# Attention with 32 f32r rows a head and maxima turned by matmul, beside 96 bf16 rows and maxima placed by DMA

## Chip, core and metric

One core of one Trainium2 chip runs the whole program. The metric is the device time of one execution in microseconds (us); times are medians of several runs.

## What is computed

Eight sequences of 256 tokens with 128 channels go through a gated attention block and a gated expert block. The attention has 16 heads of 8 channels and two softmaxes: a causal one over the sequence itself and one over a context of 256 rows.

```python
x = x + tanh(g_xattn[0]) * xattn(layernorm(x), ctx_512, ...)
x = x + tanh(g_ffn[0]) * ffn(layernorm(x), w1, w2, router_w)
# xattn
att = einsum('bhqd,bhkd->bhqk', q, k) * scale              # causal mask, then softmax, times v
attc = einsum('bhqd,bhkd->bhqk', qc, kc) * scale           # q from x, k and v from ctx_512
y = softmax(att) @ v + softmax(attc) @ vc
return y @ Wp + bp
# ffn: top 2 of 8 experts
out = einsum('tei,ehi,te->th', up * silu(gate), w2, combine)
```

## The kernel before

The work of the eight sequences ("batches") is a loop over `b`, then the experts run in four chunks of 512 tokens (`pe_chunk` and its likes); the batch loop is batch 0, a hardware loop of three times two batches, and batch 7. A batch has eight steps `s` of four heads each: even steps are causal attention, odd steps are context attention (`attn, h0 = group(s)`). Each engine runs its own program in the order in which the code is written, and semaphores join them: `pe_batch`, `dve_batch`, `act_batch`, `pool_batch` and `sp_batch` are these orders, with `j` for the head of a step.

Scores keep fp32 accuracy out of bf16 parts. A head's q and k are split in three bf16 parts each, and the stacks `qstack` and `kstack` hold 96 rows a head: the part pairs whose products count, one below the other. The parts (`part`) are written to DRAM (`sp_parts_out`, Q and QC three times) and read back in stacked order (`sp_stack`).

Each head's scores are made twice. `pe_scores` makes the plain ones with queries on the partitions, in `bank_a` (two banks), three steps ahead (`LEAD`), with the causal mask added by a matmul of `mask_qk` and `identb`. `dve_max` reduces them to row maxima, POOL splits those in three bf16 parts (`pool_split_max`), PE turns them (`pe_turn_max`), ACT copies them (`act_copy_max`) and issues a DMA that writes them as rows 96 to 98 of `qstack` (`act_place_max`). `pe_shifted` then makes the scores again with keys on the partitions, in `bank_b` (two banks), with the maxima taken off by those three rows and rows of ones in `kstack`. ACT takes exp out of the bank (`act_exp`), POOL clears what lies above the diagonal (`pool_clear`), and `pe_weigh` multiplies `probs` with the values and a column of ones (`vext`, fp32), four heads at a time on four column tiles of 32 in `bank_o`, in two halves by key tile. ACT copies `bank_o` (`act_copy_out`), PE turns it (`pe_turn_out`), DVE divides by the sums (`dve_norm_out`). At the end of a batch `pe_turn_y` and `pe_project` follow, and `dve_residual`; they run in the first steps of the next batch.

In `pe_batch` PE goes head by head: the shifted scores of a head, then the plain scores of one head three steps ahead, and between heads a half of a weighing or one piece of the next batch's front (`pe_front`: q, k, qc, kc and the values out of the normalised x, `FRONT_SLOTS`). `front_dve` and `front_mid` are the splits of those in parts.

```python
                for j in range(GH):
                    next(shift)
                    if ahead:
                        next(ahead)
                        next(ahead)
                    if j == 0 and s == 2 and not first:
                        pe_project(pe, b - 1)

                    if weigh and (j in (1, 2) if s % 2 else j in (0, 1)):
                        next(weigh)
```

## Time and profile before

| | us |
|---|---|
| median of 3 runs | 539.52 (536.8 to 541.25) |
| the profiled execution | 535.49 |
| its span, first to last instruction | 533.3 |
| PE busy in the span | 461.7 (87%), 3440 matmuls |
| DVE busy | 360.9 (68%) |
| ACT busy | 281.2 (53%) |
| POOL busy | 265.1 (50%) |
| mean granted clock of PE | 0.952 of 2.4 GHz |

PE is TensorE's matmuls, PEld its weight loads, which overlap them; DVE is VectorE, ACT ScalarE, POOL GpSimd, SP and SPq the queue that issues most DMAs. "L671" is line 671 of the kernel. The duration of one matmul counts until its result is out, so matmuls that follow each other overlap in these rows, and what one costs in a stream is the distance between starts. The same holds in a smaller measure for the other engines.
### The profile page before, as it was taken

What the parts mean: (1) busy time and instruction counts of PE and PEld (TensorE: products, weight loads), DVE (VectorE), ACT (ScalarE), POOL (GpSimd) and SP (SyncE); (2) the same over time, 40 slices, a digit from 0 to 9 for tenths busy, and PEclk for the clock granted to TensorE, in tenths of its full rate; (3) what the DMA queues carried; (4) which work ended last, traced back from release to release, by engine and by line L of the source; (5) the groups of instructions that cost most, each with busy time, mean ns of one, the idle gap of its engine ahead of it and who ended that gap; (6) DMA issues with size and microseconds to landing.
All of it is one profiled execution on the core that took longest, in us unless ns stands there. A gap on an engine that the chain in (4) does not pass through costs nothing.

```text
span 533.3 us, 12277 instructions
## 1 busy us (share of the span) xinstructions
PE 461.7 (87%) x3440; PEld 286.1 (54%) x3440; DVE 360.9 (68%) x882; ACT 281.2 (53%) x587; POOL 265.1 (50%) x595
## 2 busy tenths in 40 slices
PE   1338959979969889989879979988899999999997
PEld 1215525535535445645445645645577777777774
DVE  6426737857847577857666856974978778777664
ACT  1203745756746466856555756774354454454543
POOL 4703534544524454634544545580555555555552
PEclk9999987988979799989898999998999999999999
DMA  4660751561561182371280381000000000000000
GB/s 136 166 164 4 192 112 32 142 165 33 152 154 33 46 224 56 108 202 32 69 220 19 105 215 36 3 4 1 0 2 0 21 1 0 20 0 0 21 1 20
DMA packets 33656, 38.81 MB, mean 73 GB/s; under 512 B 2886, under 2 KB 29766, under 8 KB 31302
## 3 DMA queue, kind: packets, MB, share of 16 engines
q1 hardware_dynamic: 32652, 37.93, 27.0%
q10 hardware_dynamic: 960, 0.39, 0.3%
q8 instruction: 16, 0.26, 0.2%
q14 instruction: 28, 0.23, 0.1%
HBM read 24.29 MB, written 13.63 MB: 71 GB/s over the span
## 4 chain that ended last, share of the span: by engine, by line
PE 66%; DMA 14%; DVE 6%; issue 6%; POOL 3%; ACT 2%; SPq 2%; DVEq 0%; POOLq 0%; PEld 0%; ACTq 0%; PEldq 0%
PE psum L329 15%; PE psum L671 9%; PE psum L307 9%; DMA qstack<-mrows 9%; PE psum L649 4%; PE psum L736 3%; DMA parts<-part 3%; PE psum L650 3%; PE psum L623 3%; PE psum L646 3%; DMA kstack<-parts 2%; PE psum L698 2%; PE psum L627 2%; PE psum L685 2%; PE psum L350 2%
## 5 line engine op out<-in xcount | busy, mean ns | idle before, releaser
L918 ACT ACTIVATE probs<-psum 128x384 f32<-128x384 f32 (+1 forms) x256 | 136.8, 545 | 89.4 <-PE psum L650 53.8
L591 POOL TENSOR_TENSOR y_lo<-y,y_hi 128x512 fp32r<-128x512 f32 x63 | 81.9, 1300 | 78.9 <-ACT y_hi L549 78.8
L822 DVE TENSOR_REDUCE rowmax<-psum 128x2 f32<-128x512 f32 x128 | 85.2, 687 | 29.3 <-PE psum L628 28.5
L671 PE MATMUL psum<-probs,vext 128*32 128x256 f32 (+1 forms) x1024 | 81.1, 392 | 1.6 <-POOL probs L1033 1.1
L556 ACT ACTIVATE silu<-psum 128x512 f32<-128x512 f32 x64 | 38.2, 597 | 67.9 <-PE psum L329 67.4
L819 DVE TENSOR_REDUCE rowmax<-psum 128x1 f32<-128x128 f32 x128 | 36.7, 287 | 50.5 <-PE psum L624 49.8
L1033 POOL TENSOR_SCALAR_AFFINE_SELECT probs<-probs 128x256 f32<-128x256 f32 x128 | 52.0, 420 | 31.9 <-ACT probs L918 31.5
L500 DVE TENSOR_TENSOR gated<-silu,psum 128x512 f32<-128x512 f32 x64 | 43.9, 686 | 33.4 <-PE psum L329 31.1
L1011 POOL TENSOR_SCALAR negmax<-rowmax 128x8 f32<-128x8 f32 x64 | 15.0, 234 | 87.7 <-DVE rowmax L820 78.3
L329 PE MATMUL psum<-x_hi,w_hi 128*128 128x512 f32 (+1 forms) x128 | 52.6, 411 | 0.9 <-DVE gated L500 0.7
L649 PE MATMUL psum<-qstack,kstack 99*128 99x256 bf16 x128 | 38.3, 300 | 17.2 <-DMA qstack<-mrows 17.2
L820 DVE TENSOR_REDUCE rowmax<-psum 128x1 f32<-128x256 f32 x128 | 52.9, 413 | 0.0
L329 PE MATMUL psum<-x_hi,w_lo 128*128 128x512 f32 (+1 forms) x128 | 50.8, 397 | 0.0
L329 PE MATMUL psum<-x_lo,w_hi 128*128 128x512 f32 (+1 forms) x128 | 50.8, 397 | 0.0
L505 DVE TENSOR_TENSOR y<-gated,psum 128x512 f32<-128x512 f32 x64 | 44.0, 687 | 4.7 <-DVE gated L500 2.7
L549 ACT CAST y_hi<-y 128x512 fp32r<-128x512 f32 x64 | 39.2, 612 | 12.4 <-DVE y L505 12.4
L646 PE MATMUL psum<-qstack,kstack 99*128 99x256 bf16 x128 | 37.2, 292 | 6.9 <-DMA qstack<-mrows 6.9
L627 PE MATMUL psum<-kstack,qstack 96*128 96x256 bf16 x128 | 37.3, 291 | 5.9 <-DMA kstack<-parts 4.8
L621 PE MATMUL psum<-kstack,qstack 96*128 96x128 bf16 x128 | 30.8, 241 | 12.7 <-DMA kstack<-parts 12.2
L623 PE MATMUL psum<-kstack,qstack 96*128 96x256 bf16 x128 | 38.8, 303 | 0.0
L650 PE MATMUL psum<-qstack,kstack 99*128 99x256 bf16 x128 | 37.9, 297 | 0.0
L945 ACT COPY mrows<-psum 12x256 bf16<-12x256 bf16 x64 | 22.8, 356 | 28.0 <-PE psum L685 27.8
(131 smaller groups left out, 956.2 us busy)
## 6 DMA issues: line engine op xcount, KB each, us to landing
parts<-part SPq DMA_DIRECT2D x64, 192.0 KB, 2.8
qstack<-parts SPq DMA_DIRECT2D x16, 576.0 KB
kstack<-parts SPq DMA_DIRECT2D x48, 192.0 KB
w_stage<-w12t SPq DMA_DIRECT2D x8, 384.0 KB, 3.3
qstack<-mrows ACTq DMA_DIRECT2D x64, 6.0 KB
x_all<-x SPq DMA_DIRECT2D x1, 896.0 KB, 6.5
out<-x_all SPq DMA_DIRECT2D x3, 256.0 KB, 2.5
ctxT<-ctx_in SPq DMA_DIRECT2D x8, 64.0 KB, 5.5
```

The lines of the kernel that those rows point to most:

```text
L307: mm = nc.tensor.matmul(bank_out, w[:, e, col:col + C], yy[:, e % 2, k, :], start=e + k + i == 0, stop=e == NE - 1 and k == IT - 1 and i == 2)
L329: mm = nc.tensor.matmul(bank, w[:, e, col:col + P], xx[:, tok], start=i == 0, stop=i == 2)
L591: nc.gpsimd.tensor_tensor(y_lo[:, e % 2, k, :], y[:, e % 2, k, :], y_hi[:, e % 2, k, :].bitcast(F32), ALU.subtract).then_inc(y_split, 1)
L623: nc.tensor.matmul(a[:, P:P + T], q[:, P:T], k[:, :], start=True, stop=True)
L646: nc.tensor.matmul(s_b[:, 0:T], k[:, 0:P], q[:, :], start=True, stop=True)
L649: nc.tensor.matmul(s_b[:, 0:T], k[:, 0:P], q[:, :], start=True, stop=True)
L650: mm = nc.tensor.matmul(s_b[:, T:2 * T], k[:, P:T], q[:, :], start=True, stop=True)
L671: mm = nc.tensor.matmul(bank_o[QUAD * j:QUAD * (j + 1), T * attn + skip:T * (attn + 1)], vext[:, par, attn, key_tile, h0 + j, :], pr, star ...
L820: op = nc.vector.tensor_reduce(rowmax[:, s % 4, 1, j:j + 1], a[:, P:P + T], AX_X, ALU.max)
L822: op = nc.vector.tensor_reduce(rowmax[:, s % 4, :, j], a.rearrange("p (t k) -> p t k", t=QT), AX_X, ALU.max)
L918: nc.scalar.activation(probs[:, GH * (s % 2) + j, 0:width], bank_b[j % 2][:, 0:width], ACT.Exp, scale=SCALE).then_inc(exped, 1)
L1033: nc.gpsimd.affine_select(out=diagonal, in_=diagonal, compare_op=ALU.is_ge, fill=0.0, base=0, pattern=[[0, QT], [1, P]], channel_multiplie ...
```

## The change

The diff rewrites the attention; the experts stay.

A head now has 32 rows: of each of its 8 dimensions three copies (q as high, high, low part, k as high, low, high part, each part an f32r number) and a fourth row. The fourth row of `kstack` holds -1 and that of `qstack` 0, so that the maxima, put in the first two of the eight fourth rows of q as a high and a low part, are taken off. The four heads of a step lie on the four row groups of 32 partitions. The two parts of each of Q, K, QC and KC are written out once, 256 KB for both, and a stack is read back by three DMAs of 128 KB, one for each copy. The heads' channel order in the weights (`turned`) changes with it, on the host.

The maxima no longer go through a DMA: POOL writes two f32r parts of them in a padded tile (`mpad`, `pool_place_max`), and PE makes the shifted query of a step out of `qstack` times the identity plus `mpad` turned (`pe_turn_max`); ACT copies that to `qshift`, from which `pe_shifted` reads.

PSUM is two rings: A with two slots of two banks (plain scores of two heads; also values, turned outputs, projection), B with three banks (shifted scores of a head, turned maxima, fronts), and one bank `bank_o`. `a_ready`, `a_free`, `b_ready` and `b_free` count them, and `a_names` and `b_names` list who takes a slot in which order. `LEAD` is 2. DVE reduces two heads at once, and copies `bank_o` in place of ACT; POOL does the sum of the two attentions and the split in parts. Per step PE runs `pe_rows` for both pairs, the masks (two heads' diagonals in two matmuls), what is between, the turned maximum of the next step, what is after (among it `pe_turn_out` in odd steps), and last the whole weighing of the step before.

```diff
+        def a_names(first, last):
+            names = []
+            for s in range(STEPS):
+                scores = not (last and s + LEAD >= STEPS)
+                between = {3: None if first else "project", 4: None if last else "v"}.get(s)
+                after = {1: None if first else "out3", 2: None if first else "turn_y", 3: "out0",
+                         4: None if last else "vc", 5: "out1", 7: "out2"}.get(s)
...
+        def b_names(last):
+            names = []
+            for s in range(STEPS):
+                names += [("x", s, 2), ("x", s, 3), ("x", s, 0), ("x", s, 1)]
+                names += [FRONT_BETWEEN[s]] if s in FRONT_BETWEEN and not last else []
+                names += [("m", s)] if not (last and s + 1 >= STEPS) else []
+                names += [FRONT_AFTER[s]] if s in FRONT_AFTER and not last else []
...
-                q = qstack[par][0:ROWS, attn, h0 + j, :]
-                k = kstack[par][0:ROWS, attn, h0 + j, :]
...
+        def pe_scores(slot, par, s, j, tile):
...
+            q = qstack[par][head_rows(j), attn, g, P * tile:P * (tile + 1)]
+            k = kstack[par][head_rows(j), attn, g, :]
...
+        def pe_rows(pe, b, par, s, pair, last):
...
+            heads = (2, 3) if pair == 0 else (0, 1)
+            at = b_at(b, ("x", s, heads[0]))
+            if s == 0 or pair == 0:
+                pe.wait_ge(b_free, max_at(b, s) + 1)
+            for tile in range(QT):
+                if ahead:
+                    for j in (2 * pair, 2 * pair + 1):
+                        mm = pe_scores(slot, apar, a_s, j, tile)
+                    if tile == QT - 1 and attn == 1:
+                        mm.then_inc(a_ready, 1)
+                for i, j in enumerate(heads):
+                    if tile == 0:
+                        pe_b_wait(pe, b, ("x", s, j))
+                    mm = pe_shifted(b_slot(b, ("x", s, j)), par, s, j, tile)
...
+            nc.tensor.matmul(slot[:, 0:T], identr[:, :], qstack[par][:, attn, g, :], start=True, stop=False,
+                             skip_group_check=True)
+            for t in range(QT):
+                mm = nc.tensor.matmul(slot[:, P * t:P * (t + 1)], mpad[:, s % 2, t, :], identr[:, :], start=False,
+                                      stop=True, skip_group_check=True)
...
-                if not first:
-                    mm.then_inc(weighed, 1)
-                yield
...
+                pe_rows(pe, b, par, s, 0, last)
+                pe_rows(pe, b, par, s, 1, last)
+                if masked:
+                    pe_mask(pe, a_slot(b, ("s", s, 0)))
+                    pe_mask(pe, a_slot(b, ("s", s, 1)))
+                pe_between(pe, b, par, s, first, last)
+                pe_after(pe, b, par, s, first, last)
                 if s > 0:
-                    weigh = pe_weigh(pe, b, par, s - 1)
+                    pe_weigh(pe, b, par, s - 1)
...
+            if attn == 0:
+                op = nc.vector.tensor_reduce(rowmax[:, s % 4, heads, 0:3],
+                                             slot[:, :, 0:3 * P].rearrange("p j (c k) -> p j c k", k=P), AX_X, ALU.max)
+            else:
+                op = nc.vector.tensor_reduce(rowmax[:, s % 4, heads, 0::3],
+                                             slot.rearrange("p j (t k) -> p j t k", k=T), AX_X, ALU.max)
...
+                if ahead:
+                    dve_max(dve, ab, a_s, 0, a_slot(b, ("s", s, 0)))
+                    dve_max(dve, ab, a_s, 1, a_slot(b, ("s", s, 1)))
+                if s == 1 and not first:
+                    dve_copy_out(dve, b - 1, 3)
+                if s in (3, 5, 7):
+                    dve_copy_out(dve, b, s // 2 - 1)
...
-            act.dma_start(qstack[par][ROWS:MROWS, attn, h0:h0 + GH, :], mrows[:, s % 2, :])\
-                .then_inc(m_placed[s % 2], 16)
...
+            sp.dma_start(scratch[n], part[:, n, :, :].bitcast(F32)).then_inc(parts_out[n], 16)
...
+            for r in range(COPIES):
+                sp.dma_start(stack[par][r::ROWS_PER_DIM, n // 2, :, :].bitcast(F32),
+                             scratch[n][:, parts[r], :].rearrange("(p g) t -> p g t", g=NG)).then_inc(stacked[n], 16)
```

PE's order in step 3 of batch 0, before, from its second head on (L649 and L650 are the shifted context scores of a head, L621 to L624 the plain causal scores of a head three steps ahead with their masks, L671 a half of a weighing):

```order
L649 MATMUL psum<-qstack,kstack 128x256
L650 MATMUL psum<-qstack,kstack 128x256
L621 MATMUL psum<-kstack,qstack 128x128
L622 MATMUL psum<-mask_qk,identb 128x128
L623 MATMUL psum<-kstack,qstack 128x256
L624 MATMUL psum<-mask_qk,identb 128x128
L671 MATMUL psum<-probs,vext 32x256 x4
L649 MATMUL psum<-qstack,kstack 128x256
L650 MATMUL psum<-qstack,kstack 128x256
L621 MATMUL psum<-kstack,qstack 128x128
L622 MATMUL psum<-mask_qk,identb 128x128
```

PE's order in the same step now, from the second half of `pe_rows` on (L646 plain and L663 shifted scores of two heads each, L764 a front, L704 and L707 the turned maximum, L735 the turned output, L726 the weighing):

```order
L646 MATMUL psum<-kstack,qstack 128x256 x2
L663 MATMUL psum<-qshift,kstack 128x256 x2
L646 MATMUL psum<-kstack,qstack 128x256 x2
L663 MATMUL psum<-qshift,kstack 128x256 x2
L764 MATMUL psum<-ctxT,wck_sb 128x256
L704 MATMUL psum<-qstack,identr 128x256
L707 MATMUL psum<-identr,mpad 128x128 x2
L735 MATMUL psum<-ident,o_sb 128x128 x4
L726 MATMUL psum<-probs,vext 32x256 x4
L726 MATMUL psum<-probs,vext 32x128 x4
```

What was spread between the heads now stands in one row behind all scores: front, turned maximum, turned output, and last the whole weighing. The next step's scores stand behind it.

DVE's order in steps 0 and 1 of batch 0, before (L822 are the maxima of one head, L793 to L799 the statistics of the next batch, L807 its normalised x):

```order
L822 TENSOR_REDUCE rowmax<-psum 128x2
L793 BN_STATS stats<-x_all 128x6 x2
L797 BN_AGGR meanvar<-stats 128x2 x2
L799 TENSOR_SCALAR vareps<-meanvar 128x2
L822 TENSOR_REDUCE rowmax<-psum 128x2 x2
L807 TENSOR_SCALAR xn<-x_all,meanvar,rstd 128x128 x2
L822 TENSOR_REDUCE rowmax<-psum 128x2
```

And now (L905 and L908 are the maxima of two heads, L914 joins the parts of a causal maximum):

```order
L905 TENSOR_REDUCE rowmax<-psum 128x2x3 x2
L914 TENSOR_TENSOR rowmax<-rowmax 128x4
L879 BN_STATS stats<-x_all 128x6 x2
L883 BN_AGGR meanvar<-stats 128x2 x2
L885 TENSOR_SCALAR vareps<-meanvar 128x2
L893 TENSOR_SCALAR xn<-x_all,meanvar,rstd 128x128 x2
L908 TENSOR_REDUCE rowmax<-psum 128x2x2 x2
```

The two maxima that stood between the statistics and the normalised x, while POOL took the root, stand elsewhere now, so DVE comes to the normalised x straight from the statistics.

## Rows read from the trace of the kernel before

**Rows 1.** Stretches by stage: us, busy PE PEld DVE ACT POOL, PEclk, DMA share, GB/s
```profile
0.00:45.00 45.00, 15.72 (x68) 9.12 (x69) 20.82 (x37) 6.24 (x14) 17.50 (x30) 1.00 0.53 138
...
184.00:220.50 36.50, 33.71 (x344) 19.65 (x344) 27.70 (x76) 25.02 (x56) 19.50 (x63) 1.00 0.44 118
...
411.00:451.00 40.00, 39.75 (x172) 28.69 (x172) 30.59 (x67) 19.41 (x36) 23.13 (x18) 1.00 0.02 7
```

**Rows 2.** PE in time: the first matmul of the experts
```profile
363.22 0.76 PE L329 MATMUL psum<-x_hi,w_hi 128*128 128x512 f32 x1 [0.20 <-ACTq L1252]
```

**Rows 3.** The chain that ended last, in time: start us, us, what
```profile
98.01 0.71 PE psum L711 x4
...
338.66 0.71 PE psum L711 x4
```

**Rows 4.** Waits: who waited for whom, us, times, longest
```profile
PE psum L649 <- DMA qstack<-mrows: 17.2, 7, 4.7
```

**Rows 5.** Stretches of 2 us around two holes, columns as in 1
```profile
154.00:156.00 2.00, 0.00 (x0) 0.00 (x0) 0.00 (x0) 0.00 (x0) 0.00 (x0) 0.66 0.79 144
...
158.00:160.00 2.00, 2.00 (x15) 0.85 (x14) 0.62 (x2) 0.51 (x2) 0.00 (x0) 0.50 0.04 15
...
198.00:200.00 2.00, 0.00 (x0) 0.00 (x0) 0.46 (x2) 0.31 (x1) 0.98 (x5) 1.00 0.76 192
```

**Rows 6.** PE in time, batch 3: start us, us, what
```profile
210.49 0.27 PE L623 MATMUL psum<-kstack,qstack 96*128 96x256 bf16 x1
210.60 0.22 PE L624 MATMUL psum<-mask_qk,identb 128*128 128x128 bf16 x1
...
211.45 0.64 PE L671 MATMUL psum<-probs,vext 128*32 128x256 f32 x8
212.02 0.28 PE L646 MATMUL psum<-qstack,kstack 99*128 99x256 bf16 x1
...
214.43 0.66 PE L698 MATMUL psum<-ident,o_sb 128*128 128x128 f32 x4
214.92 0.27 PE L649 MATMUL psum<-qstack,kstack 99*128 99x256 bf16 x1
...
216.82 0.70 PE L736 MATMUL psum<-xnT,wqk_sb 128*128 128x256 f32 x2
217.36 0.27 PE L649 MATMUL psum<-qstack,kstack 99*128 99x256 bf16 x1
```

**Rows 7.** The chain in time, in the experts
```profile
411.69 0.70 PE psum L307 x3
```

**Rows 8.** PE's weight loads in time
```profile
211.45 0.16 PEld L671 LDWEIGHTS psum<-probs,vext 128*32 128x32 f32 x8 [0.21 <-ACT probs L918]
```

**Rows 9.** DVE in time
```profile
212.26 0.47 DVE L793 BATCH_NORM_STATS2 stats<-x_all 128x6 f32 x2
...
214.47 0.69 DVE L807 TENSOR_SCALAR xn<-x_all,meanvar,rstd 128x128 f32 x2
...
222.97 1.28 DVE L822 TENSOR_REDUCE rowmax<-psum 128x2 f32<-128x512 f32 x2
```

**Rows 10.** ACT in time
```profile
209.61 0.60 ACT L918 ACTIVATE probs<-psum 128x512 f32<-128x512 f32 x1 [0.24 <-PE psum L650]
...
213.70 0.88 ACT L918 ACTIVATE probs<-psum 128x384 f32<-128x384 f32 x2
214.61 0.36 ACT L945 COPY mrows<-psum 12x256 bf16<-12x256 bf16 x1
```

**Rows 11.** POOL in time
```profile
206.88 1.49 POOL L1033 TENSOR_SCALAR_AFFINE_SELECT probs<-probs 128x256 f32<-128x256 f32 x4
...
213.62 0.72 POOL L1045 TENSOR_TENSOR rstd<-vareps,minus_half 128x2 f32<-128x2 f32 x1
```

**Rows 12.** PE in time, the start: first plain and first shifted score
```profile
30.72 0.26 PE L621 MATMUL psum<-kstack,qstack 96*128 96x128 bf16 x1 [12.25 <-DMA kstack<-parts]
...
43.95 0.42 PE L646 MATMUL psum<-qstack,kstack 99*128 99x256 bf16 x1
```

More of the change, by code:

```diff
@@ new lines, in pe_between @@
+        def pe_between(pe, b, par, s, first, last):
+            if s == 3 and not first:
+                pe_a_wait(pe, b, "project")
+                pe_project(pe, b - 1, a_slot(b, "project")[:, 0, :], a_at(b, "turn_y") + 1, a_free, a_ready)
+            if last:
+                return
+            if s == 1:
+                pe_b_wait(pe, b, "xn")
+                pe_turn_xn(pe, b + 1, b_slot(b, "xn"))
+            if s == 2:
+                pe_b_wait(pe, b, "k")
+                pe_front(pe, b + 1, 1 - par, K, b_slot(b, "k"))
+            if s == 3:
+                pe_b_wait(pe, b, "kc")
+                pe_front(pe, b + 1, 1 - par, KC, b_slot(b, "kc"))
+            if s == 4:
+                pe_a_wait(pe, b, "v")
+                pe_values(pe, b + 1, 1 - par, 0, a_slot(b, "v"))
@@ new lines, in dve_batch @@
+                if s == 3 and not first:
+                    dve_residual(dve, b - 1, a_slot(b, "project")[:, 0, :], a_ready, a_free, a_at(b, "project"))
+                if s == 4 and not last:
+                    if not first:
+                        dve.wait_ge(weighed, STEPS * b)
+                    dve.wait_ge(a_ready, a_at(b, "v") + 1)
+                    dve_values(dve, b + 1, 1 - par, 0, a_slot(b, "v"))
+                if last and (s, 0) in PREPARE_FIRST:
+                    step, *piece = PREPARE_FIRST[s, 0]
+                    step(dve, 0, *piece)
```

1083 lines of the change are left out of this document (517 added, 566 removed).

## Prediction

> **What bounds the kernel now.** I read the busy times by stage first [rows 1]. Three stages: a start of 45 us with PE busy for 16, eight batches of attention, and from about 363 us [rows 2] the experts, where PE is busy 39.8 of 40 us. The diff leaves the experts alone, so they stay at 533.3 - 363.2 = 170 us. The chain in order of time gives the pace of the batches [rows 3]: `pe_project` (L711) ends up on it once a batch, first at 98.0 (batch 1) and last at 338.7 (batch 7), so six batches take 240.7 us, 40.1 each. The quickest one [rows 1] takes 36.5 us with PE busy 33.7, DVE 27.7, ACT 25.0 and POOL 19.5. So attention is held by PE, with DVE 6 us behind it.
>
> What makes 40.1 out of 36.5? The waits say: PE stood 17.2 us, seven times and at most 4.7 us, for the DMA that places the maxima in `qstack` [rows 4], which queues behind the parts and stacks of the next batch, 3.8 MB by their shapes. Then the clock: after the hole at 152 to 156 PE was granted 0.50 [rows 5], which is 1.2 of its 2.4 GHz, though a hole at 198 to 200 left it at 1.00.
>
> **Prices.** All from the stretch at full clock, start to start [rows 6]: a bf16 matmul of 256 columns 0.11 us; half of a weighing (4 matmuls of two fp32 passes, on four column tiles) 0.57; four fp32 transposes 0.49, so 0.12 each; a `pe_front` matmul 0.54 for two passes, so 0.27 a pass. A column takes 1/2.4 ns, so 512 columns of a pass stream in 0.213 and 0.055 is left for loading 128 fp32 columns; a transpose is 0.053 + 0.055 again. The weighing half is 2 x (0.213 + a short load) = 0.45, and 0.12 more for going into and out of column tiles. One f32r pass of 512 columns takes 0.70 / 3 = 0.23 [rows 7], so f32r is one pass.
>
> **PE, part by part.** Per step the plain and shifted scores become 16 matmuls of 32 rows, in four rounds of four that stand on four different row groups and four PSUM banks. Before they took about 1.8 us with the masks (16 of 0.11, or their like). No row here has row tiles. From below: all loads hidden, 4 x 0.11 = 0.45 us. From above: nothing overlaps, 16 x (0.107 + 0.055) = 2.6. The nearest row is the weighing, which is tiled by columns: four heads share one stream's time there, and its eight loads all start within 0.16 us [rows 8]. I take 0.19 a round (load 0.055, stream 0.107, a little for the other three starts), 0.75 a step. A rule of the Trainium skill speaks against this: "TensorE: Matmul & The Clock Gate", section LDWEIGHTS, says that a load costs its columns, about 107 ns for 128, however few rows it has. By that price, one after the other, a step's loads alone would be an estimated 1.7 us; by the row's 0.055 they would be 0.9.
>
> Masks are four bf16 matmuls of 256 columns, 0.44 in even steps, as before in sum. `pe_turn_max` becomes f32r: 0.16 for 256 columns and 2 x 0.12 as for a transpose, 0.4 (from below 0.23 at bf16's speed; from above 0.7, if 128 columns of f32r go at the fp32 pass price of 0.27). A weighing in one piece saves a 0.12: 1.02 in odd-numbered attention, 0.81 in causal. The rest (fronts, values, projection, transposes) is unchanged. With 6.6 us of that rest, PE's work falls from 8 x 1.8 + 8.3 + 1.7 + 6.6 = 31 us a batch to 8 x 0.75 + 1.8 + 3.2 + 7.3 + 6.6 = 25 (scores, masks where apart, turned maxima, weighings). DVE: a reduction costs 0.60 us start to start for 512 elements [rows 9], with 0.09 of tail; at 1.04 ns an element 768 take 0.87 and 1024 take 1.13, so a batch's reductions fall by some 2 us. `resid` goes too, and four 512-column copies of `bank_o` come over from ACT, which I price at 0.60 each like a reduction of as many. DVE stays a little under its 27.7, ACT falls well under its 25. No engine holds the batch by its work any more; order does.
>
> **The order, step by step.** T is where `pe_rows` of a step may start: `qshift` of the step must be copied, and PE has done the weighing before.
> Even step (causal): x2 and x3 are ready at 0.55; exp takes 0.39 each in a row, 0.49 alone [rows 10]; x1 needs x2's bank, so rounds three and four run 1.15 to 1.55; masks to 2.0; turned maximum to 2.4; weighing to 3.5. ACT's four exps and its copy (0.36 [rows 10]) end before. 3.5 us, PE the bound. DVE reduces from 2.2 to 4.1, into the next step.
> Odd step: the first pair reduces 0.55 to 1.7; the second is ready at 1.85 (x1 waits for an exp of 512 columns, 0.60 [rows 10]), to 3.0; DVE then copies `bank_o` to 3.65; only now may PE turn it (0.49), and the weighing (0.81) stands behind: 5.1 us, with PE idle for over 1 us in the middle. Before, the copy was ACT's, and PE had scores of other heads to do meanwhile.
> Step 1 is worse. In step 0 DVE does its maxima to 4.1, the statistics (0.96, from 212.26 [rows 9] to the last of its five instructions), waits for POOL's root (0.72 [rows 11]) and normalises (0.69 [rows 9]) to 6.5, which is 3.0 into step 1. POOL's four clears (1.49 [rows 11]) stand behind the root, and `pool_place_max` behind them, so the maximum of step 2 cannot be turned until 4.3, and the copy of `bank_o` ends at 6.0, after both reductions: with the turn and the weighing 7.5 us.
> Step 2 adds two fronts of 0.54 and `turn_y`: 4.8. Step 3: 5.1. Step 4 has to wait with `v` and `vc` until DVE frees the slots at 2.9 and 3.9: 5.7. Then 5.0, 3.5 and 5.1 (sum with step 0's 3.5): 40.2 us a batch. Against that the trip of the maxima through a DMA is gone, and with it the 17.2 us of waits. I allow 1.8 a batch for back edges and for the clock after PE's holes (before it was 3.6 for both and the DMA): 42.
>
> **The start.** Before, the first score runs at 30.7 and the first shifted one at 43.95 [rows 12]. Up to the first score 2.5 MB move (by the shapes: parts of 192 KB, three times for Q and QC; stacks of 576 KB); now 1.5 MB (256 and 384 KB). 1 MB less at the stage's 138 GB/s [rows 1] is 7 us; POOL's splits give back 1 or so. First score near 23, QC and KC near 29, first shifted one at 30 (26 to 36): 14 us won. Batch 0 about 40, six batches 252, the last (no scores in steps 6 and 7, no fronts) 34: 30 + 40 + 252 + 34 = 356 instead of 363.2. So 7 us are won: 526 for the span of 533.3, 528 for the run of 535.5 that it belongs to. The median of the runs shown is 0.75% above that run; with that, 532.
>
> **Rivals.**
> Slower 1: short f32r matmuls go at the fp32 price, or loads of row groups queue. The first adds 0.3 to the turned maximum and 0.3 to the rounds of each even step, 2.4 a batch; the second (0.27 to 0.32 a round) 2 to 3 a batch. Over 7.5 batches 15 to 40 us: 552 for one, up to 572 for both. The 0.055 that fp32 passes leave exposed speaks for it, [rows 8] against.
> Slower 2: the clock. PE now has a hole in every odd step and two in step 1. One stretch more of 6 us at 1.2 GHz in each batch, of which half is covered by DVE: 2.5 x 8 = 20 us, 552. The hole that changed nothing [rows 5] speaks against it.
> Slower 3: the change doesn't do what it says, row tiles do not overlap at all: 2.6 us a step instead of 0.75, 1.8 in even steps and 0.9 in odd ones, 10.8 a batch: 613. It decides from 0.25 us a round on, where the gain of the start is gone.
> Faster: the pile-up of step 1 does not form (PE's own queue holds DVE's maxima back less than I charge), 5.1 instead of 7.5: 14 us over six batches, and with rounds of 0.11 another 10: 508 to 518, say 512. For it: DVE and ACT are below 28 us of work a batch, so a batch of 36 is not excluded.
>
> **How the numbers follow.** My forecast 0.38 (532, its own range 520 to 546), slower 1 0.22, slower 2 0.12, slower 3 0.06, faster 0.22. The range 508 to 565 leaves out slower 3, the upper quarter of slower 1, and a quarter of the fast case, under 0.2 in all. A measurement here tells about 1% from nothing, so the bounds are 534.1 and 544.9. Faster: 0.22 and a good half of the forecast's own range, 0.43. Within 1%: 0.14 of the forecast and 0.04 of the slow ones, 0.18. Slower: 0.39.
>
> **What would show it.** Right: the first exp near 30 us; projections 42 us apart; even steps near 3.5 and odd ones near 5.1 us between the first plain scores; PE waiting at the turn of `o_sb` for DVE's copy; 16 row matmuls in about 0.75 us; experts still 170 us. Rounds of 0.3 or more would be slower 1; a granted clock below 0.85 over the batches slower 2. Steps 1 of about 5 us, or batches under 38, would prove the forecast wrong towards fast. Stacks that come late at steps 6 and 7 would be a wait that I have not charged.

## The result: 576.7 us after, 539.7 us before

The changed kernel takes 576.66 us (median of 4 runs, 571.76 to 581.13), the kernel before 539.69 us (536.8 to 541.25): a ratio of 1.066 with a 95% interval of 1.056 to 1.076. The forecast was 532 us in a range of 508 to 565; the kernel is slower, outside that range, and the chance on "slower" was 0.39. The profiled run took 578.65 us with a span of 576.6; its mean granted TensorE clock is 0.819, before it was 0.952. Runs of one kernel can differ by some per cent with the clock that they are granted, so a ratio here compares only runs within 1.5% of their kernel's fastest.

The page of the changed kernel: the busy times, and PE and its clock in 40 slices of 14.4 us.

```profile
PE 482.6 (84%) x3376; PEld 316.5 (55%) x3376; DVE 337.0 (58%) x627; ACT 249.6 (43%) x515; POOL 242.3 (42%) x468
...
PE   4487788788778779778888878887899999999997
...
PEclk9999878567776865987856775666799999999999
```

The clock row tells most of it. The experts' slices stand at 9, as before; from the fifth slice on attention has, but for one 9, 8s down to 5s. Stretches by stage of the changed kernel (us, busy time and instructions of PE, PEld, DVE, ACT and POOL, PEclk, DMA share, GB/s): the start, batch 0 with steps 0 to 2 of batch 1, the six batches between the first and the seventh projection (L747, the successor of L711 in [rows 3]), the quickest one of them, the rest of the last batch, the experts.

```profile
0.00:27.20 27.20, 11.27 (x45) 7.09 (x45) 13.32 (x18) 4.13 (x8) 11.21 (x26) 1.00 0.56 176
27.20:88.50 61.30, 47.99 (x453) 30.43 (x453) 34.59 (x60) 30.74 (x68) 25.26 (x70) 0.92 0.17 56
88.50:376.90 288.40, 234.98 (x2008) 146.65 (x2008) 153.12 (x266) 125.58 (x272) 105.27 (x280) 0.70 0.20 63
234.20:276.30 42.10, 32.64 (x337) 20.53 (x337) 25.51 (x45) 21.20 (x47) 17.72 (x48) 0.88 0.23 73
376.90:408.40 31.50, 26.31 (x182) 16.53 (x177) 15.22 (x37) 12.64 (x26) 11.64 (x23) 0.58 0.00 1
408.40:576.60 168.20, 162.09 (x699) 115.83 (x698) 120.72 (x248) 76.55 (x143) 88.92 (x70) 1.00 0.02 7
```

Six batches take 288.4 us, 48.1 each; before they took 240.7, 40.1 each [rows 3]. The granted clock over them is 0.70; over the same stretch of the kernel before, 98.0 to 338.7, it was 0.92. The quickest batch of the changed kernel takes 42.1 us at a clock of 0.88. The experts take 168.2 us against 170.1 [rows 2].

The start, PE in time (start us, us, engine, line, operation, idle before it):

```profile
20.59 0.47 PE L644 MATMUL psum<-kstack,qstack 32*128 32x128 f32 x2 [5.89 <-DMA kstack<-parts]
...
27.19 0.58 PE L663 MATMUL psum<-qshift,kstack 32*128 32x256 f32 x2
```

The first plain score runs at 20.6 and the first shifted one at 27.2, where they ran at 30.7 and 43.95 [rows 12]. So the start won 16.8 us, and all of it and 45 us more are gone by the experts' first matmul, which was at 363.22 [rows 2] and is now here:

```profile
408.36 0.80 PE L350 MATMUL psum<-x_hi,w_hi 128*128 128x512 f32 x1
```

An odd step at full clock, step 3 of batch 2, PE in time:

```profile
137.39 0.38 PE L646 MATMUL psum<-kstack,qstack 32*128 32x256 f32 x2
...
137.61 0.28 PE L646 MATMUL psum<-kstack,qstack 32*128 32x256 f32 x2
...
137.74 0.28 PE L646 MATMUL psum<-kstack,qstack 32*128 32x256 f32 x2
138.70 0.38 PE L663 MATMUL psum<-qshift,kstack 32*128 32x256 f32 x1 [0.67 <-ACT probs L1030]
...
139.30 0.71 PE L747 MATMUL psum<-wp_sb,yT 128*128 128x128 f32 x4
...
140.57 0.38 PE L704 MATMUL psum<-qstack,identr 128*128 128x256 f32 x1
140.79 0.34 PE L707 MATMUL psum<-identr,mpad 128*128 128x128 f32 x2
141.12 0.63 PE L735 MATMUL psum<-ident,o_sb 128*128 128x128 f32 x4
141.68 0.86 PE L726 MATMUL psum<-probs,vext 128*32 128x256 f32 x16
142.47 0.32 PE L644 MATMUL psum<-kstack,qstack 32*128 32x128 f32 x2
```

It runs from 137.39 to 142.47, 5.08 us. The rounds of four row tiles start 0.22 and 0.13 us apart, the turned maximum (L704, L707) takes 0.55, the weighing (L726) 0.79. The same kernel, three steps later, is another one. Stretches of 2 us, PE alone, around two points where the clock falls:

```profile
191.00:193.00 2.00, 0.98 (x9) 1.00 0.82 239
193.00:195.00 2.00, 1.76 (x11) 0.85 0.64 204
195.00:197.00 2.00, 2.00 (x18) 0.50 0.46 144
199.00:201.00 2.00, 0.66 (x5) 1.00 0.00 0
201.00:203.00 2.00, 1.96 (x20) 0.56 0.00 0
203.00:205.00 2.00, 1.54 (x23) 0.50 0.00 0
```

After a stretch in which PE was busy half the time the clock goes from 1.00 to 0.50 (1.2 of 2.4 GHz) while PE works at 88% and 100%; after the hole of an odd step (199 to 201) it goes again. That hole in detail, PE's rows first, then DVE's:

```profile
199.40 0.33 PE L707 MATMUL psum<-identr,mpad 128*128 128x128 f32 x2
201.04 0.92 PE L735 MATMUL psum<-ident,o_sb 128*128 128x128 f32 x4 [1.31 <-DVE o_sb L926]
201.89 1.51 PE L726 MATMUL psum<-probs,vext 128*32 128x256 f32 x16
203.33 0.47 PE L644 MATMUL psum<-kstack,qstack 32*128 32x128 f32 x2
```

```profile
197.94 2.36 DVE L908 TENSOR_REDUCE rowmax<-psum 128x4 f32<-128x1024 f32 x2 [2.25 <-PE psum L646]
200.21 0.68 DVE L926 COPY o_sb<-psum 128x512 f32<-128x512 f32 x1
```

PE has turned the maximum by 199.7 and waits 1.31 us for DVE, which reduces both pairs (2.36 us) and then copies the weighing bank (0.68). Behind the wait the weighing's 16 matmuls take 1.44 us until the next step's first score (L644), where they took 0.79 at full clock. The waits of the changed kernel (who waited for whom, us in total, times, longest):

```profile
PE psum L663 <- ACT probs L1030: 34.2, 63, 0.7
...
PE psum L735 <- DVE o_sb L926: 19.8, 18, 1.4
```

The 17.2 us for the DMA into `qstack` [rows 4] are gone. In their place stand two others, 54 us together: for the exponential that frees x1's bank, in every step, and for DVE's copy of `o_sb`, both in the prediction's order of steps. What that order did not have is the low clock.

### The profile page after: what moved, and what is told of

Read it like the earlier page. It is cut to its first block, busy times and chain, and to the rows that moved or that the text cites. A ratio compares the mean times of both kernels' runs of the same rounds, so it can differ in the third digit from the quotient of the medians.

```text
span 576.6 us, 11361 instructions
## 1 busy us (share of the span) xinstructions
PE 482.6 (84%) x3376; PEld 316.5 (55%) x3376; DVE 337.0 (58%) x627; ACT 249.6 (43%) x515; POOL 242.3 (42%) x468
## 4 chain that ended last, share of the span: by engine, by line
PE 63%; issue 14%; DVE 11%; ACT 4%; POOL 4%; DMA 2%; SPq 1%; POOLq 0%; DVEq 0%; ACTq 0%
PE psum L350 14%; PE psum L726 11%; PE psum L328 8%; DVE rowmax L908 7%; PE psum L735 4%; PE psum L663 4%; ACT probs L1030 4%; PE psum L764 3%; PE psum L652 3%; PE psum L646 2%; PE psum L770 2%; DVE rowmax L905 2%; PE psum L370 2%; PE psum L704 2%; DVE o_sb L926 2%
## 5 line engine op out<-in xcount | busy, mean ns | idle before, releaser
L663 PE MATMUL psum<-qshift,kstack 32*128 32x256 f32 x384 | 87.8, 418 | 34.5 <-ACT probs L1030 34.2
L905 DVE TENSOR_REDUCE rowmax<-psum 128x6 f32<-128x768 f32 x64 | 58.4, 953 | 99.0 <-PE psum L652 99.0
L908 DVE TENSOR_REDUCE rowmax<-psum 128x4 f32<-128x1024 f32 x64 | 76.0, 1219 | 32.0 <-PE psum L646 31.6
L726 PE MATMUL psum<-probs,vext 128*32 128x256 f32 (+1 forms) x1024 | 91.7, 497 | 0.0
L663 PEld LDWEIGHTS psum<-qshift,kstack 32*128 32x128 f32 x384 | 52.9, 235 | 51.5 <-ACT probs L1030 50.2
L726 PEld LDWEIGHTS psum<-probs,vext 128*32 128x32 f32 x1024 | 34.1, 141 | 38.1 <-issue 30.8
L350 PE MATMUL psum<-x_hi,w_hi 128*128 128x512 f32 (+1 forms) x128 | 52.4, 409 | 0.0
L735 PE MATMUL psum<-ident,o_sb 128*128 128x128 f32 x128 | 28.7, 366 | 20.0 <-DVE o_sb L926 19.8
L1048 ACT CAST qshift<-psum 128x256 fp32r<-128x256 f32 x64 | 23.9, 373 | 43.2 <-PE psum L707 43.1
L646 PE MATMUL psum<-kstack,qstack 32*128 32x256 f32 x256 | 38.8, 389 | 2.5 <-DMA kstack<-parts 1.8
L704 PE MATMUL psum<-qstack,identr 128*128 128x256 f32 x64 | 31.2, 487 | 6.0 <-POOL mpad L1126 3.4
L646 PEld LDWEIGHTS psum<-kstack,qstack 32*128 32x128 f32 x256 | 24.1, 230 | 21.9 <-issue 19.2
```

Source lines behind the costliest of these rows:

```text
L350: mm = nc.tensor.matmul(bank, w[:, e, col:col + P], xx[:, tok], start=i == 0, stop=i == 2)
L646: return nc.tensor.matmul(a[:, T * tile:T * (tile + 1)], q, k, start=True, stop=True)
L663: return nc.tensor.matmul(slot[:, T * tile:T * (tile + 1)], k, q, start=True, stop=True)
L726: mm = nc.tensor.matmul(bank_o[head_rows(j), T * attn + skip:T * (attn + 1)], vext[:, par, attn, key_tile, GH * g + j, :], pr, start=key_t ...
L735: mm = nc.tensor.transpose(slot[:, P * n:P * (n + 1)], o_sb[:, r % 2, P * n:P * (n + 1)], ident[:, :])
L905: op = nc.vector.tensor_reduce(rowmax[:, s % 4, heads, 0:3], slot[:, :, 0:3 * P].rearrange("p j (c k) -> p j c k", k=P), AX_X, ALU.max)
```

## The experiments

Batches are compared from projection to projection (the first to the seventh, six batches), with the stretch's PE busy share and granted clock. In fences the columns are those of the stretches above. The kernel before ran 4 to 7 times beside each group, with medians of 535.6 to 541.5 us. The batches of a run are read from its one profiled execution.

### Holes, first round

**Fillers in PE's holes.** A multiplication of a bf16 identity by the mask goes into banks that PE has already got and overwrites right after. All other work is untouched.

```diff
+        def pe_fill(slot, n):
+            for _ in range(n):
+                nc.tensor.matmul(slot, identb[:, :], mask_qk[:, :].unsqueeze(1).to_broadcast([P, 4, P]),
+                                 start=True, stop=True, skip_group_check=True)
...
                 pe_a_wait(pe, b, f"out{r}")
+                pe_fill(a_slot(b, f"out{r}")[:, 0, :], 6)
```

The same 6 stand ahead of the turn of `out3`, 4 ahead of PE's wait for `xn` and 4 ahead of its wait for `max_lo` in step 1, and 2 ahead of x1's shifted scores in every step.

> Edit: TensorE multiplies a bf16 identity by the mask (512 columns, no use of the result) into the bank it is about to write anyway: 6 times ahead of its wait for the copied weighing bank in odd steps, 4 ahead of its waits for the normalised rows and for the maximum in step 1, 2 ahead of the shifted scores of the second head pair. Nothing on DVE, ACT or POOL changes. Theory A (the holes in TensorE's work lower the granted clock, and the low clock stretches every step): the granted clock of the batches rises from 0.71 to 0.95 or more, the fillers cost little since they lie in idle time, a batch goes from 48.1 us back to 42 to 43, and the kernel from 577 to 535 to 545. Rival B (the low clock comes from the row tiles themselves, or is only a by-product that costs nothing): the clock stays near 0.7, and the kernel is the same or slower by the fillers' own time, 577 to 620.

Measured: 542.3 us (539.45 to 544.55), 1.0015 [0.9956, 1.0073] of the kernel before; 34 us less than the changed kernel without them.

```profile
85.80:343.80 258.00, 239.68 (x2292) 140.59 (x2292) 152.91 (x266) 125.56 (x272) 105.13 (x280) 0.97 0.23 72
85.80:127.00 41.20, 39.47 (x385) 23.24 (x385) 25.56 (x45) 21.27 (x47) 17.74 (x48) 1.00 0.25 77
```

The clock of the six batches goes from 0.70 to 0.97 and a batch from 48.1 to 43.0 us; two of the six take 46 and 47 us, the first and most others 41.1 at 1.00. Work added at no use makes the kernel 6% faster. What the clock costs is thus 48.1 - 41.1 = 7 us a batch, and the order that the prediction worked out, 40.2 a batch, is what stands at full clock, to within 1 us. Theory A's numbers hold; that the cause lies in holes alone is not told by it, since full-array work was added too.

**DVE's copy ahead of its maxima (odd steps).**

```diff
+                if s == 1 and not first:
+                    dve_copy_out(dve, b - 1, 3)
+                if s in (3, 5, 7):
+                    dve_copy_out(dve, b, s // 2 - 1)
                 if ahead:
                     dve_max(dve, ab, a_s, 0, a_slot(b, ("s", s, 0)))
                     dve_max(dve, ab, a_s, 1, a_slot(b, ("s", s, 1)))
-                if s == 1 and not first:
-                    dve_copy_out(dve, b - 1, 3)
-                if s in (3, 5, 7):
-                    dve_copy_out(dve, b, s // 2 - 1)
```

> Edit: in odd steps VectorE copies the weighing bank out before its two maxima, not behind them; the same instructions otherwise. Theory A: TensorE's hole in each odd step (its wait for that copy) goes; an odd step at full clock goes from 5.1 to about 3.6 to 4 us, some 1.2 us four times a batch, and a part of the lost clock comes back with it: batches of 40 to 44 us, the kernel at 520 to 550. Rival B (the holes are no cause of the low clock): only the direct gain of 4 x 1.2 x 8 or 35 us at the most, with the granted clock of the batches unchanged at 0.71. Rival C (VectorE is the bound, so its order gives nothing): 577 within 1%, the wait only moves to the maxima.

Measured: 553.89 us. Three runs took 553.5 to 554.7, among them the profiled one, and one took 535.92; there is no interval for that spread.

```profile
85.70:360.00 274.30, 230.29 (x2009) 147.91 (x2009) 154.10 (x267) 126.22 (x272) 104.17 (x279) 0.71 0.21 66
```

PE's wait for `o_sb` is gone, and a batch takes 45.7 us instead of 48.1, at a clock of 0.71. In the profiled run this is Rival B's outcome: a direct gain (2.4 a batch), no clock back. With the largest of the regular holes gone the clock over the batches stayed where it was, which the theory of holes does not explain. The run of 535.92 us left no profile. Its clock over the whole span is 0.85, where the other three have 0.83 to 0.84 and the changed kernel 0.77 to 0.83; its time would fit Theory A, and why it was 18 us quicker is open.

**Statistics ahead of the maxima (step 0).**

```diff
                 ab, _, a_s = later(b, par, s, LEAD)
+                if s == 0 and not last:
+                    dve_statistics(dve, b + 1)
                 if ahead:
                     dve_max(dve, ab, a_s, 0, a_slot(b, ("s", s, 0)))
...
-                if s == 0 and not last:
-                    dve_statistics(dve, b + 1)
```

> Edit: in step 0 VectorE takes the next batch's statistics before its two maxima, not behind them; the same instructions otherwise. Theory A: TensorE's wait for the normalised rows in step 1 shrinks by 1.5 to 2.5 us a batch; the direct gain is 12 to 18 us, with some clock on top: 550 to 568. Rival C (the chain through the maxima of step 0 is what step 1 waits for): the maxima of step 0 come 1 us later and TensorE's wait goes there, 577 within 1%.

Measured: 565.62 us (559.34 to 571.67), 1.041 [1.032, 1.049] of the kernel before.

```profile
84.80:361.50 276.70, 226.67 (x2009) 142.63 (x2009) 152.94 (x267) 125.25 (x272) 106.60 (x280) 0.72 0.21 66
```

46.1 us a batch, 2.0 less, as Theory A had it for the wait (1.5 to 2.5), at 0.72, so again almost without the clock; over the whole that is 11 us, just under the 12 to 18 expected.

**Both.** 

> Both moves of VectorE's work together. Theory A: the two gains add up and the granted clock rises to 0.85 or more, since the large holes are gone: batches of 37 to 41 us and a kernel at 500 to 530. Rival B: the gains of the two add up, but the clock stays at 0.71: 530 to 560. Rival C: no better than the better of the two.

Measured: 521.38 us (520.19 to 522.89), 0.963 [0.958, 0.968] of the kernel before.

```profile
76.90:325.40 248.50, 211.99 (x2008) 134.27 (x2008) 152.28 (x266) 125.05 (x272) 104.55 (x280) 0.78 0.24 74
```

41.4 us a batch at 0.78, so some clock comes back. In the profiled runs the two moves together gain more than their sum (6.7 a batch against 2.4 + 2.0). That they do so in general is not shown: by the quicker run of the first move (535.92) the gains over the whole are 41 and 11 us alone and 55 together. The time is in Theory A's range (500 to 530), the clock between its 0.85 and Rival B's 0.71, and the kernel already beats both by moving five lines of DVE's program.

### Which work counts

If a busy PE alone held the clock up, it should not matter what the fillers use of the array. The next runs ask that. The texts on record for the 32-row and the 32-column fillers say 22 fillers a batch; by the edit they are 6 in four odd steps, 2 in eight steps and 8 in step 1, 48 a batch, and the same in the full fillers above, so the comparison isn't touched.

**The same fillers with 32 of 128 rows**: `identb[0:32, :]` by `mask_qk[0:32, :]`.

> The 22 idle-time fillers a batch of the first run of fillers, with 32 rows of the array in place of 128 (32 rows of the same identity and mask, so one row tile each); everything else is as there. Theory A (holes in TensorE's work are what lowers the clock, whatever the work uses of the array): like the full fillers, a granted clock of 0.95 or more in the batches and 535 to 548 us. Rival B (the row tiles, 32 of the 128 rows at work, count as little work, and only full-array work holds the clock up): the clock of the batches stays at 0.7 to 0.8 and the kernel at 560 to 585.

Measured: 634.17 us (624.8 to 644.37), 1.174 [1.161, 1.187] of the kernel before. The batches, and 6 us of one of them:

```profile
105.70:444.20 338.50, 320.13 (x2292) 180.03 (x2292) 153.59 (x266) 126.17 (x272) 104.56 (x279) 0.68 0.17 54
212.00:218.00 6.00, 6.00 (x38) 2.79 (x38) 0.55 (x2) 0.47 (x1) 0.32 (x1) 0.50 0.00 0
```

PE is busy 95% of the batches, without a hole in the second stretch, and the clock is 0.68 and 0.50. Over whole spans the four runs show 0.77 to 0.80, where the full fillers show 0.95 to 0.99. Each filler streams the same 512 columns. So a busy engine does not keep this clock up: Rival B holds against the theory of holes (its 560 to 585 us were too few). A batch takes 56.4 us, since fillers at half clock no longer fit into their holes. The Trainium skill ("TensorE: Matmul & The Clock Gate", section on the HAM clock gate) has the clock follow how busy the TensorE has been; here, at 95% busy and a clock of 0.68, the measurement decides, and it says that the rows at work count too.

**The same with 32 of 128 columns**: `identb[:, 0:32]`, all rows, output on 32 partitions.

> The 22 full fillers a batch once more, but with 32 of the array's 128 columns (128 rows as in the full ones), the shape that the weighing's matmuls have; each still takes 512 columns of data through the array. Theory D (formed after the fillers of 32 rows, which filled the same holes and left the clock at 0.65: what keeps the clock up is how much of the array works, rows times columns): a granted clock of the batches of 0.65 to 0.75 and 600 to 640 us. Rival A (a busy TensorE is enough): 0.95 and 535 to 548. Theory D2 (rows count, columns do not): as A, 535 to 548.

Measured: 550.56 us (548.52 to 552.37), 1.023 [1.014, 1.032] of the kernel before.

```profile
86.40:349.20 262.80, 243.70 (x2292) 137.90 (x2292) 152.85 (x266) 125.58 (x272) 105.07 (x280) 0.98 0.23 71
```

Clock 0.98: narrow output costs nothing of the clock, Theory D (rows times columns) falls, D2 (rows count, columns do not) holds for the clock. The time is 8 us above the full fillers', at the same clock and 43.8 us a batch, and 3 us above the 548 that D2 allowed; what that comes from was not followed up. The weighing, 128 rows by 32 columns, is then no suspect. The scores, 32 rows by 128 columns a tile, are.

**Scores and shifted scores over all 128 rows**, in the changed kernel itself, without fillers. The scores of four heads are summed by this, so a part of the computation is another one.

```diff
-            q = qstack[par][head_rows(j), attn, g, P * tile:P * (tile + 1)]
-            k = kstack[par][head_rows(j), attn, g, :]
+            q = qstack[par][:, attn, g, P * tile:P * (tile + 1)]
+            k = kstack[par][:, attn, g, :]
```

`pe_shifted` is changed in the same way, in its `k` and `q`.

> The changed kernel with its scores and shifted scores multiplied over all 128 rows of the stacks in place of the head's own 32, so that no row tiles are used and the four matmuls of a round run one behind the other; this part of the computation is therefore another one (the scores of the four heads are summed), and the time is read for the clock alone. Theory D (thin matmuls count as little work): the clock of the batches rises from 0.70 to 0.90 or more though the holes in the odd steps stay, and the longer rounds (16 matmuls a step at 0.11 us in place of 4 rounds of 0.19, about 1 us a step) are paid back by it in part: 560 to 600 us. Rival A (only the holes count): the holes stay, the clock stays below 0.8, and the longer rounds come on top: 600 to 640 us.

Measured: 578.62 us (565.52 to 580.31). The six batches, and the two large waits, over the whole span:

```profile
94.30:379.60 285.30, 238.76 (x2010) 182.17 (x2010) 153.41 (x266) 125.70 (x272) 105.47 (x280) 0.93 0.21 64
```

```profile
PE psum L735 <- DVE o_sb L926: 29.2, 30, 1.5
...
PE psum L663 <- ACT probs L1030: 12.4, 53, 0.5
```

The clock is 0.93 where it was 0.70 (over whole spans 0.93 to 0.98 in its four runs, 0.77 to 0.83 in the changed kernel's), with a busy share of 84% against 81%. Theory D's clock and time hold, and Rival A's do not. But the run does not change the rows alone. The wait for DVE's copy grew (29.2 against 19.8 us), while the one for the exponential, which comes in every step, shrank (12.4 against 34.2 us, at most 0.5 against 0.7), since the longer rounds cover it. So with all rows the large holes leave the clock at 0.93; how much of the rise comes from the rows and how much from the shorter small holes this run cannot tell. What the row tiles save is no more than what the low clock costs: at 47.6 us a batch, four matmuls in a row at 0.93 are as quick as four side by side at 0.70.

### Where the holes still matter

**Full fillers in the odd steps alone** (6 ahead of each turned `o_sb`).

> Only the 6 fillers ahead of TensorE's wait for the copied weighing bank in the odd steps (the hole of about 1.3 us); the others are left out. Theory A1 (that hole is what brings the clock down, the largest of those that return in every odd step): the clock of the batches at 0.85 to 0.95, the kernel at 540 to 560. Theory A2 (each of the holes brings it down by itself, the ones of 0.6 to 0.9 us in every step too): 0.75 to 0.85, the kernel at 555 to 572. If row tiles were the cause: 0.70 and 577 or more.

Measured: 554.65 us (552.58 to 555.29), 1.036 [1.028, 1.044] of the kernel before.

```profile
90.20:355.80 265.60, 221.42 (x2153) 134.23 (x2153) 153.13 (x267) 125.70 (x272) 105.43 (x280) 0.91 0.22 69
```

Half of the fillers give 0.91 of the clock and 44.3 us a batch. A1 holds in its numbers. But the copy moved ahead took the same hole away and left 0.71 (over whole spans 0.83 to 0.85, where this run has 0.91 to 0.94): so it was the full-array work in the hole, more than its closing, that raised the clock.

**One tile of 32 rows, two side by side, one of 64 rows**, in those same places. The edit for two tiles, from full fillers; the other two take `[0:32, :]` and `[0:64, :]` of both operands:

```diff
             for _ in range(n):
-                nc.tensor.matmul(slot, identb[:, :], mask_qk[:, :].unsqueeze(1).to_broadcast([P, 4, P]),
+                for j in range(2):
+                    nc.tensor.matmul(slot[:, j, :], identb[head_rows(j), :],
+                                     mask_qk[head_rows(j), :].unsqueeze(1).to_broadcast([32, 4, P]),
...
```

> The 6 fillers ahead of the wait for the copied weighing bank in the odd steps, as in the run with these alone, but of 32 rows of the array in place of 128. By the rows that the two fillers of every hole showed (128 rows 0.97, 32 rows 0.68): a granted clock of the batches near that of the changed kernel itself, 0.68 to 0.75 (with 128 rows it was 0.91), and 575 to 600 us. If the busy share alone counted: 0.91 and 555.

> The same 6 fillers, each as two row tiles of 32 rows side by side, in two banks. If tiles that run side by side count together: like one tile of 64 rows, above the clock of the 32-row fillers by what the 64-row fillers show. If each counts as thin work: like the 32-row fillers. With a price for the second tile's issue of at most 6 x 0.06 us a hole on top.

> The same 6 fillers as one tile of 64 rows. If the clock follows the rows at work step by step: between the 32-row fillers and the full ones, 0.75 to 0.85 and 560 to 575 us. If there is one bound that 64 rows already pass: 0.91 and 555, as with full fillers; if they do not pass it: as with 32 rows.

Measured, in that order: 635.59 us (1.181 [1.168, 1.194] of the kernel before), 619.62 us (1.140 [1.125, 1.155]) and 634.43 us (1.185 [1.176, 1.195]). Their batches, one fence each:

```profile
103.70:431.00 327.30, 289.69 (x2152) 166.43 (x2152) 154.22 (x266) 125.93 (x272) 104.56 (x279) 0.68 0.18 55
```

```profile
100.90:423.80 322.90, 275.95 (x2297) 160.08 (x2297) 153.83 (x267) 125.78 (x273) 104.55 (x279) 0.72 0.18 57
```

```profile
100.00:417.20 317.20, 276.17 (x2153) 159.66 (x2153) 154.10 (x267) 126.02 (x273) 104.61 (x279) 0.73 0.18 57
```

The 12 fillers of one hole in the run with two tiles, once at half and once at full clock:

```profile
138.71 2.53 PE L669 MATMUL psum<-mask_qk,identb 32*128 32x512 bf16 x12
...
154.04 1.47 PE L669 MATMUL psum<-mask_qk,identb 32*128 32x512 bf16 x12
```

Six fillers of one 32-row tile take 2.74 and 1.46 us in these places; twelve on two tiles take no longer, so the tiles do run side by side. The clock of the batches is 0.68, 0.72 and 0.73; over whole spans 0.77 to 0.78, 0.80 to 0.82 and 0.78 to 0.79. Two tiles of 32 rows do at least as much for the clock as one of 64, and more than one of 32: that speaks for tiles counting together. It is a step of 0.03 to 0.04, on kernels that are themselves 14 to 18% slower, so I leave it as likely, not settled. With 64 rows the clock is near that of 32 (0.73 against 0.68), far from the 0.91 of 128, and below the 0.75 to 0.85 of a clock that follows the rows step by step. The runs with 32 and with 64 rows were far slower than the 575 to 600 and the 560 to 575 expected: at half clock six fillers take 2.5 to 2.7 us in a hole of 1.3, four times a batch.

### A version that beats both

**Both moves and a few full fillers**: 2 ahead of x1's shifted scores in each step, 4 ahead of the values in step 4, 2 ahead of the turned rows.

> Both moves of VectorE's work (copy of the weighing bank and statistics ahead of the maxima) and on top of them 2 fillers ahead of the last shifted scores of each step, 4 ahead of the values in step 4, 2 ahead of the turned rows. Theory A: the granted clock of the batches goes from 0.79 to 0.95 or more, a batch from 40 us to 35 to 37, the kernel from 521 to 487 to 505. Rival C (at 40 us a batch another chain sets the pace, that through exponentials and maxima, and the clock is paid only in cover): the clock rises and the kernel stays within 1% of 521.

Measured: 485.81 us (480.81 to 487.45), 0.905 [0.897, 0.914] of the kernel before.

```profile
80.00:290.40 210.40, 203.52 (x2139) 124.86 (x2139) 150.01 (x267) 124.79 (x272) 104.29 (x280) 0.99 0.28 87
```

**Both moves, and step 4's values behind the turned maximum**, no fillers: from `pe_between` to `pe_after`, behind `pe_turn_max`.

```diff
-            if s == 4:
-                pe_a_wait(pe, b, "v")
-                pe_values(pe, b + 1, 1 - par, 0, a_slot(b, "v"))
...
             if s == 4 and not last:
+                pe_a_wait(pe, b, "v")
+                pe_values(pe, b + 1, 1 - par, 0, a_slot(b, "v"))
                 pe_a_wait(pe, b, "vc")
```

> Both moves, and in step 4 TensorE's first half of the values stands behind the turned maximum in place of ahead of it, so that its wait for the maxima (0.92 us) has 0.6 us of work ahead of it; no filler. Theory A: the direct gain is 0.5 us a batch or 4 us, and if this hole is one of those that bring the clock down (in the traced batch it fell 1 us behind it), some 2 to 3 us a batch more: 500 to 518. Rival C: 521 within 1%, since the hole only gets a new place.

Measured: 506.85 us (502.9 to 510.38), 0.945 [0.935, 0.955] of the kernel before. Six batches, and the quickest of them:

```profile
76.50:308.30 231.80, 196.45 (x2009) 125.31 (x2009) 151.64 (x267) 125.00 (x273) 104.34 (x280) 0.86 0.25 79
234.60:269.00 34.40, 28.54 (x337) 18.82 (x337) 25.04 (x45) 21.12 (x47) 17.53 (x48) 1.00 0.29 90
```

38.6 us a batch at 0.86, the quickest 34.4 at 1.00, with all its row tiles and no filler, and with PE idle for 5.9 of these 34.4 us, in waits of at most 0.7. So row tiles with holes of that size can run at full clock. The first five batches of this one execution do the same work, yet take 42.3 us at 0.76 down to 34.4 at 1.00; what decides between them is not shown. One instruction group in another place makes 0.945 of 0.963.

**That version with 2 full fillers a step** ahead of x1's shifted scores.

> Both moves of VectorE's work, the values behind the turned maximum, and only 2 full fillers a step ahead of the last shifted scores. Theory (the hole of 0.6 us in every step is the one that is left): granted clock of the batches 0.95 or more, a batch of 35 us, 480 to 492 us, the same as the version with three kinds of fillers or up to 1% faster. Rival (holes in step 1 still bring the clock down): clock 0.90, 492 to 500.

Measured: 485.31 us (483.17 to 485.92), 0.900 [0.892, 0.908] of the kernel before.

```profile
81.40:289.90 208.50, 195.15 (x2104) 121.08 (x2104) 149.98 (x266) 124.81 (x272) 104.04 (x280) 1.00 0.29 88
```

34.75 us a batch at a clock of 1.00, with 16 useless matmuls of 0.21 us in each. Against the batch without fillers at the same clock (34.4) that is 0.3 us more: they lie in PE's wait for the exponential. The same time with three kinds of fillers and with this one says that the others were not needed once step 4 was reordered.

## Why the prediction was wrong, point by point

**Right: the stages and the start.** The experts take 168.2 us (predicted 170), the first shifted score comes at 27.2 (30, in 26 to 36).

**Right: the prices.** Rounds of row tiles 0.22 and 0.13 us apart where 0.19 was taken; the turned maximum 0.55 where 0.4 was, inside 0.23 to 0.7 and half of what slower 1 adds for it; the weighing 0.79 for 0.81. The estimate by the Trainium skill's LDWEIGHTS rule ("TensorE: Matmul & The Clock Gate"), 0.107 us for each load one behind the other, would be 0.43 a round; the trace shows about half of that and less. The same page, section on packing small matmuls, has loads overlap with running matmuls where their row groups differ, and with that the trace agrees. So slower 3 (613 us, tiles that don't overlap) is excluded, and slower 1 is not what happened: at full clock the rounds are short.

**Right: the order.** In the quickest batch, steps 4, 5 and 6, at full clock, take 5.64, 5.08 and 3.37 us from first plain score to first plain score (predicted 5.7, 5.0, 3.5); step 2 takes 4.5 (4.8). Steps 7, 0 and 1 fall partly to 1.2 GHz and take 5.8, 5.4 and 7.1 (5.1, 3.5, 7.5); in a batch of the run with full fillers that stays at full clock (173 to 214 us) they take 5.1, 3.4 and 7.9. PE waits where it was said, for DVE's copy behind both maxima, 1.31 us at a time. With fillers the batch is 41.1 us at full clock; the sum of steps was 40.2.

**Wrong: the term for the clock.** The step that failed is "I allow 1.8 a batch for back edges and for the clock after PE's holes (before it was 3.6 for both and the DMA)", and with it the price of slower 2, "one stretch more of 6 us at 1.2 GHz in each batch", 2.5 a batch. Measured are 7 us a batch for the clock (48.1 against 41.1), and 7.9 beyond the 40.2 for the whole term, since the clock is low not in one stretch but in more than half of the time: 0.70 on average, as a mix of 0.50 and 1.00. Over six batches that makes 36.4 us of the 52.4 by which the experts' first matmul (408.4) is later than forecast (356); slower 2's own sign, a granted clock below 0.85 over the batches, is what the trace shows. The mechanism had been named, with a chance of 0.12 and a third of its price.

Two things misled. The hole at 198 to 200 in the kernel before, which left the clock at 1.00 [rows 5], was taken as a measure of what PE may do; but that kernel's scores use 96 or 99 rows and its other work mostly 128 [rows 6], and the change replaces just the scores by row tiles of 32. That holes may mean something else beside thin work was in no term. The 32-row fillers show that rows matter, and the 128-row scores point the same way. And the price was taken once a batch, although holes and thin rounds return in every step: at half clock a step lasts longer and its PE work is drawn out, as in the weighing's 1.44 for 0.79 us.

**Wrong: the last batch.** From its projection to the experts 31.5 us, where 34 for the whole batch left some 17 (steps 0 to 2 at 3.5 + 7.5 + 4.8, and the start of step 3). In the fastest version, at a clock of 0.80, the same piece still takes 24.8 us:

```profile
289.90:314.70 24.80, 21.13 (x186) 12.03 (x184) 15.02 (x36) 12.48 (x26) 11.66 (x23) 0.80 0.01 2
```

In the kernel before it took 24.5 (338.66 [rows 3] to 363.22 [rows 2]), at a clock of 0.99. So some 7 of the missing 15 us are hardly the clock's. The experts' preparation, which the last batch carries in its steps 4, 5 and 7, was not charged; PE's own part of it took 3.4 us in the changed kernel, and what makes up the rest is not shown. Batch 0 with three steps of batch 1 took 61.3 us for 57 by the same sum. Over the whole: 36 + 15 + 4, less 3 of the start, makes the 52.

**Shown and not shown.** Shown: the clock is most of the missing time (full fillers give back 34 us of the 45 beyond the forecast and leave all other work as it is), and the rows of the added matmuls matter for it (32 rows 0.68, 128 rows 0.97, at busy shares of 95% and 93%), while their columns do not (0.98). Likely, not settled: that the changed kernel's own row-tiled scores lower it beside its holes. With all rows the clock is 0.93, but the small holes are shorter in that run too. Neither is enough by itself in every case: the large holes stay in the run with all rows, and the batch of 34.4 us runs at 1.00 with row tiles and small holes. But in the same places thin fillers left PE 95% busy and the clock at 0.68, so closed holes do not help where thin work closes them. Not shown: how much of the fall four tiles side by side cause, and how much the time in which fewer run; I changed the tiles only as a whole.

## To carry to other kernels

Where a rewrite makes TensorE's work thinner (row tiles, fewer rows, shorter rounds) or leaves it holes in every step, price the batch at both clock levels before counting the gain, and read the granted clock in short stretches beside the busy share. Holes can then cost more than their own length: order the other engines so that TensorE's holes close (here DVE's copy and statistics ahead of its maxima, 577 to 521 us), and only what is left may be filled with useless full-row matmuls (to 485).

## What the chip showed unexpectedly

- With PE busy 95% of a stretch of 338 us, the granted clock was 0.68 when the added matmuls used 32 of the array's rows, and 0.97 when they used 128; with 32 of the columns and all rows it was 0.98.
- Thin fillers made the kernel slower than idle holes did: 635.6 us with 24 fillers of 32 rows a batch, 576.7 without them, 554.7 with 24 of 128 rows.
- Five batches with the same work in one execution ran at granted clocks from 0.76 to 1.00 and took 42.3 to 34.4 us (both moves, values late, no fillers).
